# A decoder layer: the small steps of three LayerNorms formed on GpSimd in one chain

**Trace summary.** One profiled execution on the slowest core, in us unless ns is written; L12 is line 12 of the kernel. 1 busy time (PEld: TensorE's weight loads), 2 busy tenths in 40 slices (PEclk: granted clock), 3 DMA queues, 4 the chain that ended last, 5 costly groups with the idle time before them and its releaser, 6 DMA issues. The chain is left out here.

```text
span 1941.4 us, 55360 instructions
## 1 busy us (share of the span) xinstructions
PE 1506.7 (78%) x19716; PEld 1192.8 (61%) x19716; DVE 1611.9 (83%) x2805; ACT 1293.7 (67%) x2198; POOL 919.0 (47%) x891
## 2 busy tenths in 40 slices
PE   0279999888898898898988989984997987100898
PEld 0258888777787787787877878762333432000787
DVE  6668999898898898998988989972887896788786
ACT  0047777676777676776767777763664887687575
POOL 5036878677677776776777768872000000000000
PEclk9789999999899998998999999986999998655899
DMA  2044444334343443433343433322256677684686
GB/s 95 16 115 113 124 111 122 116 105 121 94 126 103 118 120 100 117 107 112 108 126 99 122 103 115 95 78 93 101 208 253 227 256 281 231 289 165 227 310 232
DMA packets 231475, 279.20 MB, mean 144 GB/s; under 512 B 52304, under 2 KB 184672, under 8 KB 231264
## 3 DMA queue, kind: packets, MB, share of 16 engines
q1 hardware_dynamic: 231264, 276.06, 43.9%
HBM read 160.70 MB, written 108.79 MB: 139 GB/s over the span
## 5 line engine op out<-in xcount | busy, mean ns | idle before, releaser
L1014 POOL TENSOR_TENSOR self_p_lo<-self_p,self_p_hi 128x512 f16<-128x512 f32 x256 | 297.2, 1161 | 132.5 <-ACT self_p L740 124.1
L1000 POOL TENSOR_TENSOR cross_u<-cross_y,cross_mx 128x480 f32<-128x480 f32 x256 | 252.9, 988 | 174.8 <-DVE cross_mx L867 173.3
L1014 POOL TENSOR_TENSOR cross_p_lo<-cross_p,cross_p_hi 120x512 f16<-120x512 f32 x256 | 297.1, 1161 | 6.1 <-ACT cross_p L740 6.0
L1614 PE MATMUL bank<-w_down_t,o_hi 128*128 128x256 f16 x384 | 105.7, 275 | 149.5 <-DVE o_lo L1581 149.5
L1067 POOL PARTITION_ALL_REDUCE stats<-stats x5 | 1.8, 357 | 457.6 <-DVE stats L1060 444.7
L738 ACT ACTIVATE self_p_hi<-bank 128x512 f16<-128x512 f32 x256 | 152.4, 595 | 87.3 <-PE bank L608 87.2
L848 DVE TENSOR_REDUCE self_mx<-bank 128x4 f32<-128x512 f32 x256 | 174.6, 682 | 37.0 <-PE bank L574 36.4
L1212 PE MATMUL bank<-x_hl,w_gu_t 128*128 128x512 f16 x384 | 149.0, 388 | 58.9 <-DVE x_hl L1325 27.1
L738 ACT ACTIVATE cross_p_hi<-bank,shift 120x512 f16<-120x512 f32 x256 | 178.7, 698 | 15.2 <-PE bank L608 14.8
L853 DVE SCALAR_TENSOR_TENSOR self_u<-bank,self_mx 128x512 f32<-128x512 f32 x256 | 176.9, 691 | 11.0
L860 DVE SCALAR_TENSOR_TENSOR cross_y<-bank,mask_c 128x480 f32<-128x480 f32 x256 | 165.6, 647 | 21.4 <-PE bank L592 21.4
(11 more groups left out here) (213 smaller groups left out, 5329.2 us busy)
## 6 DMA issues: line engine op xcount, KB each, us to landing
q_stack<-q_scratch SPq DMA_DIRECT2D x192, 128.0 KB, 2.7
raw_up_scratch<-stage SPq DMA_DIRECT2D x32, 768.0 KB, 3.6
f_up_in<-raw_up_scratch SPq DMA_DIRECT2D x32, 768.0 KB, 4.8
d_up_in<-raw_up_scratch SPq DMA_DIRECT2D x26, 768.0 KB, 6.2
q_scratch<-q_t SPq DMA_DIRECT2D x64, 256.0 KB, 2.5
x_scratch<-x SPq DMA_DIRECT2D x64, 256.0 KB, 2.2
k_blk<-k_scratch SPq DMA_DIRECT2D x192, 64.0 KB, 2.4
raw_gate_scratch<-stage SPq DMA_DIRECT2D x16, 768.0 KB, 3.5
```

What stands on the lines that cost most here:

```text
L1000: pool.tensor_tensor(C.u[:, r, :].rearrange("p (h n) -> p h n", h=HU), C.y[:, r, :].rearrange("p (h n) -> p h n", h=HU), C.mx[:, r, :].uns ...
L1014: pool.tensor_tensor(att_.p_lo[0:n, kk % 4, :], att_.p32[0:n, kk % 2, :], att_.p_hi[0:n, kk % 4, :], ALU.subtract).then_inc(att_.s_lo, 1)
```

**Timings so far.**

| what | value |
|---|---|
| median of the runs | 1944.86 us |
| the profiled execution: its own time, its span | 1943.17 us, 1941.4 us |
| mean granted clock of TensorE in it, share of full | 0.919 |
| busy over the whole span: TensorE, VectorE, ScalarE, GpSimd | 1506.7, 1611.9, 1293.7, 919.0 us |
| busy between 400 and 1200 us (attention loop): TensorE, VectorE, ScalarE, GpSimd | 718.73, 714.71, 582.46, 587.12 us |
| busy between 1390 and 1941 us (feed-forward part): GpSimd | 1.41 us |

**Reference program.**

```python
def _layernorm(x, axis=-1, eps=1e-05):
    m = jnp.mean(x, axis=axis, keepdims=True)
    v = jnp.var(x, axis=axis, keepdims=True)
    return (x - m) / jnp.sqrt(v + eps)

x = x + self_attention(_layernorm(x))                   # window of 64, 16 heads
x = x + cross_attention(ctx_1024, _layernorm(x), mask)  # 120 context positions
x = x + quantised_ffn(_layernorm(x))                    # 768 wide, scales over all of x
```

**Change tried.** VectorE stops behind bn_aggr: its two reductions that formed variance plus epsilon and the negated mean are gone, and so is the column that held epsilon. GpSimd forms both with a tensor_scalar each, waits, takes the power, waits, and multiplies to get off. ScalarE no longer forms off; it waits for one count of s_off instead of forming two columns itself. A semaphore that nothing used is gone.

```diff
         class Norm:
-            STEPS = 2 * NT + 2
+            STEPS = 2 * NT
             def __init__(self, name):
                 self.part = sb(f"{name}_bn_part", [P, NT, 6], F32, a)
-                self.mve = sb(f"{name}_mean_var_eps", [P, NT, 3], F32, a)
+                self.mv = sb(f"{name}_mean_var", [P, NT, 2], F32, a)
...
                 def apply_norm(ln, dst, src, b, job_name, more):
-                    act.wait_ge(ln.s_rstd, b + 1)
-                    for t in range(NT):
-                        act.activation(ln.off[:, t:t + 1], ln.nm[:, t:t + 1], ACT.Copy,
-                                       scale=ln.rstd[:, t:t + 1]).then_inc(ln.s_off, 1)
                     if more:
                         act.wait_ge(s_job[job_name], b)
-                    act.wait_ge(ln.s_off, NT * (b + 1))
+                    act.wait_ge(ln.s_off, b + 1)
...
                     for t in range(NT):
-                        dve.bn_aggr(ln.mve[:, t, 0:2], ln.part[:, t, :]).then_inc(ln.s_stats, 1)
-                    dve.wait_ge(ln.s_stats, ln.STEPS * b + 2 * NT)
-                    dve.tensor_reduce(out=ln.ve[:, :], in_=ln.mve[:, :, 1:3], axis=AX.X,
-                                      op=ALU.add).then_inc(ln.s_stats, 1)
-                    dve.tensor_reduce(out=ln.nm[:, :], in_=ln.mve[:, :, 0:1], axis=AX.X, op=ALU.add,
-                                      negate=True).then_inc(ln.s_stats, 1)
+                        dve.bn_aggr(ln.mv[:, t, :], ln.part[:, t, :]).then_inc(ln.s_stats, 1)
...
-                for ln in (LN1, LN2, LN3):
-                    dve.memset(ln.mve[:, :, 2:3], EPS)
...
                 def rstd(ln, b):
                     pool.wait_ge(ln.s_stats, ln.STEPS * (b + 1))
+                    pool.sem_inc(ln.s_seen, 1)
+                    pool.tensor_scalar(ln.ve[:, :], ln.mv[:, :, 1], EPS, None, ALU.add).then_inc(ln.s_rstd, 1)
+                    pool.tensor_scalar(ln.nm[:, :], ln.mv[:, :, 0], -1.0, None, ALU.mult).then_inc(ln.s_rstd, 1)
+                    pool.wait_ge(ln.s_rstd, 3 * b + 2)
                     pool.tensor_tensor(ln.rstd[:, :], ln.ve[:, :], half[:, :], ALU.pow).then_inc(ln.s_rstd, 1)
+                    pool.wait_ge(ln.s_rstd, 3 * b + 3)
+                    pool.tensor_tensor(ln.off[:, :], ln.nm[:, :], ln.rstd[:, :], ALU.mult).then_inc(ln.s_off, 1)
```

More of the change, by code:

```diff
@@ L433, in decoder_kernel @@
         s_vwin = sem("v_windows_ready")
-        s_hmax = sem("h_max_ready")
         QLD, KLD, VCOPY = 16 * 3, 16 * 6, 16 * 2
```

**Outcome.** Change in run time: +1.3%.

The kernel after the change takes 1971.13 us (median of four runs, 1965.05 to 1974.95) where the kernel before takes 1946.70 us in the same comparison: a ratio of 1.0129, 95% interval 1.0089 to 1.0170. It is slower by 24.4 us. The profiled execution took 1974.95 us with a span of 1973.2 us.

What follows compares the result with a forecast made beforehand. VectorE and TensorE were taken to alternate as the attention loop's limit. Saving 0.52 less 0.1 gave 0.42 us per batch, times 32 is 13.4 us; 1944.9 less that is about 1931 us, range 1918 to 1949.

Steps and rivals of the forecast that it cites:

- the term for the low part of the cross probabilities: In the attention loop, cross probabilities' low part reaching TensorE later was allowed 0.1 us per batch as a cost.
- VectorE saves 0.26 us per LayerNorm: Behind the aggregation, the next maximum starts after 0.16 us instead of 0.42; LN1 and LN2 give 0.52 us per batch.
- GpSimd gets 0.4 to 0.6 us per LayerNorm: GpSimd's three added two-column operations and two waits for its own results were estimated at 0.4 to 0.6 us per LayerNorm.
- the two waits of GpSimd that were to take the new work up: Around LN2, GpSimd's waits of 0.56 us for statistics and 0.76 us before the subtraction absorb much of its added work.
- The strongest way to slower: LN1 and LN2 delay the low part 1.5 us, past TensorE's slot 6 slack: 0.5 us per batch, 1961 us; slower 0.14.
- LN3's share on VectorE: After LN3's statistics, VectorE's saving falls into its 1.04 us wait for scores and gives nothing.
- ScalarE's two offset products per LayerNorm: ScalarE loses two offset products of 319 ns per LayerNorm, taken to be mostly slack.

**Why the prediction was wrong.**

The prediction was 1931 us, faster by 0.7%; the kernel became slower by 1.3%. The step that failed is the term for the low part of the cross probabilities, 0.1 us per batch: the low part came 1.47 us later and TensorE waited 1.10 us for it, where slack had been assumed. The fall of TensorE's clock behind such a wait was put at nothing.

The main cause of the measured loss is TensorE's clock. GpSimd's longer chain of LN1 and LN2 makes the low part late, and TensorE stands idle for 1.10 us in slot 6. The loop's body holds two batches, and one of them lies across the jump back to its start. In nine of ten of these batches (three of ten before the change) the granted clock then falls from 1.00 to 0.50, from 2.4 to 1.2 GHz, in the middle of the V projection: slot 6 takes 6.01 us on average instead of 4.58. Where the clock stays up, the change costs nothing: between 400 and 1200 us the loop's other batches take 35.53 us before and after. With the same wait filled by useless products, and the low part as late as ever, the clock stayed at 1.00, slot 6 took 4.58 us in all these batches, and the kernel took 1905.91 us instead of 1971.13 us. That is more than the loss, since the clock then also held through seven of ten jumps.

Point by point:

- VectorE saves 0.26 us per LayerNorm, 0.52 us per batch for LN1 and LN2. This was right. The next maximum starts 0.16 us behind the aggregation instead of 0.42 us, and TensorE's wait for the shifted scores fell from 1.48 to 0.95 us a time. With VectorE's saving alone, without new work on GpSimd, slots 3 and 4 became 0.41 us shorter in batches without the jump and some 0.5 us in those with it, and the kernel took 1922.53 us against 1947.02 us (ratio 0.9861).
- GpSimd gets 0.4 to 0.6 us per LayerNorm. This term was mis-sized. It got 0.89 us around LN2: each of the three operations on two columns is busy for 0.20 to 0.22 us, the two tensor_scalars start 0.30 us apart, and with the waits the way from the first operation to the next work is 1.54 us where the power alone took 0.65 us. The prediction took a small operation to be short because the subtraction of 480 columns takes only 0.99 us; that row says what 480 columns cost and nothing of the fixed part. The Trainium skill, "GPSIMD Engine Reference", section "2.1 Instruction dispatch", tells of a fixed way that each instruction takes through a broadcast and a software dispatcher before any element is touched; the trace agrees that an operation on two columns isn't nearly free, at 0.22 us.
- 0.1 us per batch is left for a later low part. This step failed by most. LN1's chain and LN2's both stand ahead of that one low part: from the start of the cross subtraction of slot 4 to its end it took 5.12 us before and 6.59 us after. Of the two waits of GpSimd that were to take the new work up, the 0.76 us stand ahead of the next subtraction, behind the low part in GpSimd's order, and can't make it earlier; the 0.56 us are ahead of it, and covered only a part. At full clock the delay costs 0.66 us per batch instead of 0.1: batches without the jump take 34.87 us with VectorE's saving alone and 35.53 us with GpSimd's chain as well. With the three operations added alone, and VectorE and ScalarE as before, the kernel took 1987.95 us (ratio 1.0212); with the whole change, but LN2's chain moved behind the low part, it took 1929.55 us (0.9902), 7.0 us more than with VectorE's saving alone.
- The strongest way to slower: the prediction put it at 0.5 us net per batch and 1961 us, when the low part comes 1.5 us late, past TensorE's slack in slot 6. The path and the 1.5 us were what happened (1.47 us), in a case that had a chance of 0.14. Its price was the delay alone. At full clock the net is 0.00 and not 0.5 us: in batches without the jump, slots 6 and 7 lose 0.48 us, and VectorE's saving in slots 3 and 4 pays 0.44 us back. What it left out is that TensorE's clock falls behind the wait: 1.88 us more in each batch with the jump. The eleven of them are 20.4 us longer together in the profiled executions, and four batches at the loop's two ends, which hold no jump and lost the clock too, 7.0 us. That its 1961 us lies nearer the measured 1971.13 us is luck.
- The clock wasn't in the prediction at all, though the kernel before showed it: its matmuls of the V projection have a mean of 287 to 292 ns where other projections of that shape have 272 or 273 ns, since three of ten batches with the jump already had the fall in slot 6. Two of these rows, from 400 to 1200 us of the kernel before (busy, mean ns of one; the first is the V projection):

```profile
L541 PE MATMUL bank<-w,xn_t 128*128 128x256 f16 x84 | 24.4, 290 | 0.0
...
L541 PE MATMUL bank<-w,self_o_t 128*128 128x256 f16 x84 | 22.9, 273 | 0.0
```

The Trainium skill, "TensorE: Matmul & The Clock Gate", section "What's actually happening", says that the low state is the default and that activity lifts it; the trace agrees, with 0.50 granted behind the waits and 1.00 once the longer of them was filled with products. Its section "HAM oscillation — how this bites in real kernels" tells of the same loss behind waits for DMA, longer ones than the 1.02 and 1.10 us here, where the engines waited for are VectorE and GpSimd.
- LN3's share on VectorE was to give nothing, as it falls into VectorE's wait for scores (1.04 us in the row read). Over the whole kernel nothing else could be told: with the new chain for LN3 alone it took 1943.32 us (ratio 0.9984, 0.9968 to 1.0001). But the step holds for half of the batches only. The row is from a batch with the jump; in the next one the same maximum starts without a wait:

```profile
859.37 0.25 DVE L899 BATCH_NORM_AGGREGATE ln_mean_var_eps<-ln_bn_part 128x2 f32<-128x6 f32 x2 [0.16 <-DVE ln_bn_part L895]
...
859.79 0.68 DVE L848 TENSOR_REDUCE self_mx<-bank 128x4 f32<-128x512 f32 x1
```

There LN3's share gave 0.28 us per batch (35.25 instead of 35.53 us with the new chain for LN3 alone).
- ScalarE's two offset products per LayerNorm were called slack. Nothing speaks against it: with LN2's offset so late that ScalarE waits 1.4 us for it, the kernel was still faster than before.

What stays open: why the clock falls in slot 6 of some batches and not of others. Between 400 and 1200 us it is those with the jump, but the four other batches that lost it hold none, and one batch with the jump kept it behind the same waits of 1.02 and 1.10 us. The length of the first wait doesn't decide it either: it is 0.87 or 0.88 us in the batches between 400 and 1200 us without the jump, which all kept the clock, and 0.71 to 0.85 us in three that lost it. No run changed these things one at a time.

**What to carry to other kernels.**

Before small operations are moved to an engine that is idle half of the time, look at what stands behind them in its program order and who waits for that: here the change made the kernel 1.3% slower, and 1.0% faster once one of its three chains stood behind a single operation instead of ahead of it. Price a small operation by a row of a small one, not by a large one divided. Where a trace shows TensorE's granted clock falling, price a wait by what the work behind it takes at half clock too: here the late low part cost slot 6 0.19 us where the clock stayed up, and 1.43 us on average in the batches where it mostly fell. A slot whose length has two values in the trace was the sign of it.

**What the runs showed of the hardware.**

Useless work made the kernel faster than any version here without it: ten products per batch, 1.19 us in all, put where TensorE would have waited for GpSimd, took the kernel from 1971.13 to 1905.91 us, 2.1% below the kernel before. They held the clock not only in slot 6 but in seven of ten passes through the loop's jump, where it fell in all ten with VectorE's saving alone (slot 0 at 0.52 to 0.54 granted). Slots 0 and 1 of these batches took 4.36 and 3.40 us with the products, and 7.24 and 4.00 us with that saving alone.

A product or a sum of two columns on GpSimd is busy for 0.20 to 0.22 us, about a fifth of the 0.99 us for 480 columns; the reductions that they replace took 0.15 and 0.16 us on VectorE and overlapped there, so that both together, with the wait ahead of them, held it for 0.26 us.
